# Second layer's sampling: sums by accumulating transposes on TensorE, two GpSimd products per chunk added on VectorE in SBUF, x tents in PSUM

**Profile.** One profiled execution on the slowest core, in us unless ns is written; L12 is line 12 of the kernel. 1 busy time (PEld: TensorE's weight loads), 2 busy tenths in 40 slices (PEclk: granted clock), 3 DMA queues, 4 the chain that ended last, 5 costly groups with the idle time before them and its releaser, 6 DMA issues.

```text
span 295.1 us, 2939 instructions
## 1 busy us (share of the span) xinstructions
PE 234.4 (79%) x908; PEld 134.6 (46%) x910; DVE 196.2 (66%) x476; ACT 57.0 (19%) x94; POOL 140.1 (47%) x196
## 2 busy tenths in 40 slices
PE   0959298988988789978883586889899788899990
PEld 0725096763336642224531142457578746343430
DVE  7767779979875387573309859998977144326286
ACT  1411924210001164513111000010101301310100
POOL 5300009786951509713404929999996010000560
PEclk9997969999996579999995769999999997799997
DMA  3529970000000000000166000000000000000000
GB/s 114 160 50 187 203 196 0 0 0 3 1 1 0 0 1 3 0 0 0 26 154 125 0 1 0 0 1 3 0 0 0 2 0 0 1 2 0 0 18 18
DMA packets 5759, 9.37 MB, mean 32 GB/s; under 512 B 2390, under 2 KB 2926, under 8 KB 5742
## 3 DMA queue, kind: packets, MB, share of 16 engines
q1 hardware_dynamic: 5742, 9.18, 13.3%
HBM read 7.48 MB, written 1.69 MB: 31 GB/s over the span
## 4 chain that ended last, share of the span: by engine, by line
PE 40%; DVE 30%; POOL 15%; issue 6%; ACT 5%; DMA 1%; DVEq 1%; POOLq 0%; ACTq 0%
POOL ring L265 12%; PE ps L1011 5%; PE ps L906 5%; PE ps L746 4%; PE ps L764 3%; DVE ps L1176 3%; PE ps L876 3%; DVE big L279 3%; PE ps L932 2%; DVE cm L1123 2%; DVE xn L1079 2%; PE ps L699 2%; PE ps L813 2%; DVE ring L287 2%; PE ps L727 2%
## 5 line engine op out<-in xcount | busy, mean ns | idle before, releaser
L265 POOL TENSOR_TENSOR ring<-big 128x384 f32<-128x384 f32 x72 | 59.2, 861 | 9.4 <-PE ps L906 4.6
L297 POOL TENSOR_TENSOR big<-big 128x512 f32<-128x512 f32 x30 | 32.0, 1095 | 38.6 <-ACT big L621 32.9
L906 PE MATMUL ps<-ring,ident 128*128 128x384 f32 x100 | 38.0, 523 | 10.2 <-POOL ring L265 5.7
L746 PE MATMUL ps<-ring,ident 128*128 128x192 f32 x126 | 26.4, 362 | 8.6 <-DVE ring L287 8.4
L1484 DVE TENSOR_TENSOR ps<-ps,ring 128x384 f32<-128x384 f32 x46 | 25.8, 562 | 9.6 <-PE ps L906 8.4
L906 PEld LDWEIGHTS ps<-ring,ident 128*128 128x128 f32 x100 | 19.1, 202 | 26.3 <-DVE ring L265 7.2
L746 PEld LDWEIGHTS ps<-ring,ident 128*128 128x128 f32 x126 | 22.6, 208 | 12.8 <-DVE ring L287 12.8
L433 POOL TENSOR_TENSOR rstd<-veps,mhalf 128x4 f32<-128x4 f32 x8 | 8.3, 1032 | 39.3 <-DVE veps L1075 39.2
L691 PE MATMUL ps<-zero,ident 128*128 128x512 f32 x34 | 22.7, 815 | 1.6 <-DVE big L1402 1.6
L554 POOL TENSOR_TENSOR big<-big 128x256 f32<-128x256 f32 (+1 forms) x12 | 7.6, 635 | 34.4 <-DVE big L1562 33.7
L265 DVE TENSOR_TENSOR ring<-big,ps 128x384 f32<-128x384 f32 x36 | 19.5, 546 | 0.1
(11 more groups left out here) (270 smaller groups left out, 397.5 us busy)
## 6 DMA issues: line engine op xcount, KB each, us to landing
big<-pad SPq DMA_DIRECT2D x8, 392.0 KB, 9.5
big<-pad SPq DMA_DIRECT2D x8, 240.0 KB, 5.5
w<-in_w_dram SPq DMA_DIRECT2D x2, 512.0 KB
w<-in_w_dram SPq DMA_DIRECT2D x2, 256.0 KB
pad<-img SPq DMA_DIRECT2D x8, 64.0 KB, 2.1
pad<-zero SPq DMA_DIRECT2D x1, 484.0 KB, 3.9
pad<-zero SPq DMA_DIRECT2D x1, 400.0 KB, 4.5
x<-in_x_dram SPq DMA_DIRECT2D x1, 256.0 KB, 2.6
```

The lines of the kernel that those rows point to most:

```text
L265: return eng.tensor_tensor(V(ring, 0, slot * SP, [[1, P], [NJ * C, 3], [C1, NJ * G1], [1, C1]]), bigv((py + dy) * SLAB1 + (dx + j0) * C, [ ...
L297: return eng.tensor_tensor(dst, bigv(wy * SLAB0 + wx * C, [C0, J * G0], [1, C0]), table, ALU.mult)
L746: return mm(bank(px + dx, 0, P, [1, 3 * J * G0], off=dy * J * G0), ident[:, :], ring[:, slot + 3 * px * J * G0:slot + 3 * (px + 1) * J * G ...
L906: mm(bank(1 + i % 2, 0, P, [1, SP]), ident[:, :], ring[:, slot * SP:slot * SP + SP], start=(n == 0), stop=(n == len(srcs) - 1)).then_inc(s ...
```

**Timings so far.**

- median of 3 runs: 295.47 us (294.94 to 296.95)
- profiled execution: span: 295.1 us
- busy share TensorE, VectorE, GpSimd, ScalarE: 79%, 66%, 47%, 19%
- sampling, first GpSimd product to `u_ps`: 160.6 to 234.3 us

**Task.**

```python
def _L1_conv_ref(x, w_init, b_init, w_off, b_off, w_dw, b_dw, w_pw, b_pw):
    K, G = 3, 4
    x = conv_same(x, w_init, b_init)                 # 1x1, 64 -> 64
    xg = x.reshape(B, H, W, G, 16)
    for g in range(G):
        xi = xg[:, :, :, g, :]
        offsets = conv_same(xi, w_off[g], b_off[g])  # 3x3, 18 numbers per position
        sampled = sample_with_offsets(xi, offsets, K)
        h = depthwise_same(sampled, w_dw[g], b_dw[g])  # 3x3 over 9*16 channels
        outs.append(conv_same(h, w_pw[g], b_pw[g]))    # 1x1, 144 -> 16
    return jnp.concatenate(outs, axis=-1)
```

**Patch.**

**Sampling.** The items are gone: a chunk is worked on as a whole. A term is one pixel's product for a chunk, 1152 elements in two instructions of 576 (one for each column). VectorE makes 5 terms per chunk (`S_DVE`), GpSimd 4 (`S_POOL`). VectorE adds two of GpSimd's four terms (`ADDED`) to two of its own, in SBUF, in two instructions of 576 each (L1434). The seven terms that are left (`TERMS`) are added by TensorE, as transposes that accumulate in PSUM (`transposed_sum`, nine of 128 x 128 per term), so that their sum comes out transposed, and the separate transposes are gone. ScalarE copies the three banks to SBUF as before. Elements lie in another order, in blocks of 128 across (tap, channel); a column and group's 144 elements straddle two blocks, and one table `w_u`, made by GpSimd from a larger input `w_t`, replaces `w_ua`, `w_ub` and their inputs. GpSimd's slots are now 4 of 1152 elements in `big`, VectorE's 5 in `ring`.

**Ahead of the sampling.** The x tents go to PSUM, each tent is now two instructions of 288 elements, and `pair_weights` reads one operand from PSUM. Two small instructions and one of 576 elements put `near` (no offset over one pixel in this partition) into the weights. GpSimd's L535 is gone. `flag_finish` became `largest_offset`, ahead of `pair_weights`, and the wait for the flag stays behind them.

```diff
@@ program: products
-            return eng.tensor_tensor(V(ring, 0, slot * SP, [[1, P], [NJ * C, 3], [C1, NJ * G1], [1, C1]]),
-                                     bigv((py + dy) * SLAB1 + (dx + j0) * C, [C, 3], [C1, NJ * G1], [1, C1]),
+            if who == "pool":
+                weights = bigv(AD + d * J * GP1 + j * G1, [3 * J * G1, 3], [J * G1, 3], [1, G1], [0, C1])
+            else:
+                weights = bank(0, 0, P, [3 * NJ * G1, 3], [NJ * G1, 3], [1, G1], [0, C1], off=i * K * NJ * G1 + n * G1)
+            return eng.tensor_tensor(term_slot(who, k, n * K * C, [3 * C1, 3], [C1, 3], [K * C1, G1], [1, C1]),
+                                     bigv(dy * SLAB1 + (dx + j) * C, [SLAB1, 3], [C, 3], [C1, G1], [1, C1]),
                                      weights, ALU.mult)
...
+        def x_tent1(k):
+            return bank(4, 0, P, [1, J * GP1], off=k * J * GP1)
...
+                pair = eng.tensor_tensor(dst, y_tent(dy), x_tent1(dx), ALU.mult)
@@ GpSimd
-            pool.wait_ge(sem("val1"), 1)
-            gp.tensor_scalar(ml[:, :], val1[:, :], -1.0, None, ALU.mult).then_inc(sem("neg_val1"), 1)
             pool.wait_ge(sem("slab1"), 128)
...
+            for k in range(NC * len(S_POOL)):
+                if k < len(S_POOL):
+                    pool.wait_ge(sem("pairs"), PAIRS.index(S_POOL[k]) + 1)
+                if k >= POOL_SLOTS:
+                    ci, i = divmod(k - POOL_SLOTS, len(S_POOL))
+                    if i in ADDED.values():
+                        pool.wait_ge(sem("s_dve"), NJ * (len(S_DVE) * ci + list(ADDED)[list(ADDED.values()).index(i)] + 1))
+                    else:
+                        pool.wait_ge(sem("s_pe"), SUMMED("pool", ci, OWN.index(i)))
+                for column in range(NJ):
+                    sample_product(gp, "pool", k, column).then_inc(sem("s_pool"), 1)
@@ TensorE
+            def transposed_sum(dst, columns, first, last):
+
+                return mm(dst, columns, ident[:, :], is_transpose=True, start=first, stop=last, skip_group_check=True)
...
+            for ci in range(NC):
+                if ci > 1:
+                    for part in range(TAPS_BY[-1], TAP_PARTS):
+                        taps_out(ci - 2, part)
+                for t in range(len(TERMS)):
+                    add_term(ci, t)
+                    if ci:
+                        for part in range(TAPS_BY[t], TAPS_BY[t + 1]):
+                            taps_out(ci - 1, part)
+            for part in range(TAPS_BY[-1], TAP_PARTS):
+                taps_out(NC - 2, part)
+            for part in range(TAP_PARTS):
+                last = taps_out(NC - 1, part)
+            last.then_inc(sem("u_ps"), 1)
@@ VectorE
+                    elif i in ADDED:
+                        for n in range(NJ):
+                            sample_product(v, "dve", k, n).then_inc(sem("s_own"), 1)
+                        added, done = len(ADDED) * ci + list(ADDED).index(i), len(S_POOL) * ci + ADDED[i]
+                        for n in range(NJ):
+                            dve.wait_ge(sem("s_own"), NJ * added + n + 1)
+                            dve.wait_ge(sem("s_pool"), NJ * done + n + 1)
+                            mine = term_slot("dve", k, n * K * C, [1, K * C])
+                            v.tensor_tensor(mine, mine, term_slot("pool", done, n * K * C, [1, K * C]), ALU.add
+                                            ).then_inc(sem("s_dve"), 1)
...
@@ numbers
+SP = NJ * K * C
+POOL_SLOTS, DVE_SLOTS = 4, 5
+S_DVE = (0, 1, 2, 3, 4)
+S_POOL = (5, 6, 7, 8)
 PAIRS = S_POOL + S_DVE
+ADDED = {2: 1, 4: 3}
+TERMS = ("pool", "dve", "dve", "dve", "pool", "dve", "dve")
+TAP_PARTS = 2 * NJ * G1
+TAPS_BY = (0, 0, 2, 4, 6, 8, 10, 12)
```

More of the change, by code:

```diff
@@ L125, in program @@
         flagf = sb("flagf", P, 4)
+        near = sb("near", P, 2)
         flagi = sb("flagi", 1, 4, dt=I32)
@@ L146, in program @@
         b_of = sb("b_of", 72, 1)
[L147 to L151, removed]
+        w_t = sb("w_t", P, 2 * NJ * G1 * (K + C1) + 2 * G1)
+        w_u = sb("w_u", P, 2 * NJ * G1 * K * C1)
         b_ta = sb("b_ta", P, C)
@@ L335, in _ @@
             load(b_of[:, :], "b_of", "w_of")
-            load(w_ta[:, :], "w_ta", "w_dp")
-            for hf in range(2):
-                load(w_tb[C * hf:C * hf + C, :], "w_tb", "w_dp")
+            load(w_t[:, :], "w_t", "w_dp")
             load(b_tb[C:C + 1, :], "b_pw", "w_dp")
@@ L929, in ninth_tap_out, with add_term @@
+            def add_term(ci, t):
+                who = TERMS[t]
+                if who == "pool":
+                    k = ci * len(S_POOL) + OWN[TERMS[:t].count("pool")]
+                    made, count = sem("s_pool"), NJ * k
+                else:
+                    k = ci * len(S_DVE) + TERMS[:t].count("dve")
+                    made, count = sem("s_dve"), NJ * k
+                first, last = t == 0, t == len(TERMS) - 1
                 for n in range(NJ):
-                    j = NJ * ci + n
+                    if first and ci:
+                        pe.wait_ge(sem("st"), (NJ + 1) * (ci - 1) + n + 1)
+                    pe.wait_ge(made, count + n + 1)
@@ L931, in ninth_tap_out @@
                     for g in range(G1):
-                        last = mm(bank(4 + g, 0, P, [1, K * C1], off=j * 3 * C1),
-                                  bigv(STB + ci * P, [1, P]),
-                                  w_ub[:, n, g * K * C1:(g + 1) * K * C1], start=False, stop=(j == J - 1),
-                                  skip_group_check=True)
-                return last
+                        done = transposed_sum(bank(1 + n, 0, P, [1, P], off=g * P),
+                                              term_slot(who, k, (n * G1 + g) * P, [1, P]), first and g == 0, last)
@@ new lines, in add_term, with taps_out @@
+                    if last:
+                        done.then_inc(sem("st_ps"), 1)
+                if first and ci:
+                    pe.wait_ge(sem("st"), (NJ + 1) * ci)
+                done = transposed_sum(bank(3, 0, P, [1, P]), term_slot(who, k, NJ * G1 * P, [1, P]), first, last)
+                done.then_inc(sem("s_pe"), 1)
+            def taps_out(ci, part):
+                ng, tail = part % (NJ * G1), part // (NJ * G1)
+                n, g = divmod(ng, G1)
+                j = NJ * ci + n
+                block = ng + tail
+                if part in (0, G1, TAP_PARTS - 1):
+                    pe.wait_ge(sem("st"), (NJ + 1) * ci + (1, 2, 3)[block // G1])
+                return mm(bank(4 + g, 0, P, [1, K * C1], off=j * 3 * C1), bigv(ST + (ci * 9 + block) * P, [1, P]),
+                          w_u[:, (ng * 2 + tail) * K * C1:(ng * 2 + tail + 1) * K * C1], start=(j == 0 and tail == 0),
+                          stop=(j == J - 1 and tail == 1), skip_group_check=True)
@@ L1511, in _ @@
+                sampling(general=True)
+            with dve.Else():
+                sampling(general=False)
             dve.wait_ge(sem("u_ps"), 1)
```

326 lines of the change are left out of this document (96 added, 230 removed).

**Outcome.** Run time went down by 5.0%.

The changed kernel takes 280.76 us (median of 4 runs, 278.66 to 283.78; the longest of them is in the chip's slower state and isn't in the ratio) beside 295.21 us for the kernel before on the same chip (293.10 to 296.95): a ratio of 0.950, 95% interval 0.943 to 0.958. The profiled execution has a span of 277.7 us, 17.4 less than before, where the medians differ by 14.5. The two aren't the same measure: wherever an execution has both on record, its span is 1.7 to 1.8 us under its time for the kernel before and 2.1 to 2.2 for the changed one. So the profile before, with a span of 295.1 us, is of an execution of about 296.9 us (estimate), not of the median one.

The account below looks back on a forecast made before the run. It saw GpSimd, TensorE and VectorE within 15% of each other, GpSimd busiest. `u_ps` 12.8 us earlier less 1 for the clock: 295.1 - 11.8 = 283.3 span, plus 0.4 gives 283.7 us; range 279 to 311, likeliest case 279 to 289.

Parts of the forecast that it names:

- The start: Ahead of the sampling: VectorE begins to sample at about 165.2 us, 4.3 earlier than before; GpSimd begins at 161.7.
- The reason given for the PSUM operand: In `pair_weights`: with one operand in PSUM, nine pairs no longer meet GpSimd and take 3.3 us for 7.91.
- The price of an add: VectorE's adds in the sampling: the first of a pair waits 0.6 us and takes 0.67, the second costs 1.72.
- two pairs 6.0. Sum 13.4 us per chunk: VectorE's steady part: four adds cost 6.0 us; with weights copy and ten products a chunk takes 13.4, for three chunks.
- The range's lower end: VectorE's adds in the sampling at 1.1 us in the mean: sums end at 210.6, 4.8 us less, time 279.
- TensorE's price: TensorE in the sampling: 63 transposes at 0.107 us and sixteen taps, 3.9 us, make 10.6 us per chunk.
- Under VectorE's 13.4, so hidden: Sampling: TensorE's 10.6 us per chunk hides behind VectorE's, if accumulating transposes cost like plain ones and the clock stays up.
- The clock: TensorE in the first chunk: its clock may fall once for lack of work, 0 to 2 us, taken as 1.
- Rival 1: In the sampling transposes don't hold the clock up, TensorE's work doubles: `u_ps` at 248.5, time 309.5; chance 0.31.
- Rival 2: In the sampling an accumulating transpose takes two passes, 17.4 us per chunk on TensorE: `u_ps` at 235, time 296; chance 0.05.
- Rival 3: VectorE's adds each wait for a whole GpSimd product, near 1.9 us: 289 us; upper end of the 0.61 forecast case.
- The edits taken at nothing: Making `w_u` on GpSimd, 4.8 us, hides in its 5.03 us wait; larger input `w_t`, below 1 us if uncovered.

Follow-up runs that it names:

- experiment 6: The changed kernel with `largest_offset` put behind `pair_weights` again, as before the change: 283.90 us, ratio 0.963 to the kernel before.
- experiment 5: The changed kernel with the x tents back in SBUF, so `pair_weights` has both operands there: 284.34 us, ratio 0.967 to the kernel before.

**Why the prediction was right, and where it wasn't.**

The forecast was 283.7 us, and 280.76 came. That the two are within 2.9 us is in part luck: `u_ps` came 4.0 us earlier than forecast and the stages behind it took 1.5 less, but the median lies 3.1 us above the profiled span where 0.4 was added. That 0.4 compared the span of one execution with the time of another (see the section on the result). Step by step:

- **The start** was right. First weights copy predicted at 165.2 us, measured 164.02: 0.6 of the difference is the stage's earlier start, and the load of the flag cost 0 where 0.7 was taken. GpSimd's first product predicted at 161.7, measured 161.17. **The reason given for the PSUM operand failed**: "9 x 0.36 = 3.3 for 7.91" came (3.3), but with the x tents in SBUF the nine pairs cost VectorE the same. What PSUM gains is 2.8 us of stage by another way, GpSimd's first product, which is not held off. Why the two engines alternated before and not there stays open.
- **The price of an add** was right where GpSimd works: the pairs that meet its products are 1.12 to 1.56 us and then 1.72, where 1.27 and 1.72 were taken, and chunk 0 took 12.90 us for 13.4. **The number of such adds was mis-sized**: the step "two pairs 6.0. Sum 13.4 us per chunk" was used for three chunks, and holds for one. The sixteen adds cost 17.5 us in place of 20.7, since GpSimd pauses for slots from 184 us on. The prediction knew that it "runs at most one chunk ahead, for want of slots", and didn't ask which adds would fall into those waits. The sums ended at 210.24 for 215.4: 1.2 us of that are the start, 4.0 the first three chunks, 36.2 us for 40.2. The range's lower end, adds of 1.1 us in the mean and 210.6, is what came nearest. The last chunk, 9.98 us, was as worked out (10.0).
- **TensorE's price** was right: 10.8 us per chunk for 10.6, a tap 0.123 us per pass. **"Under VectorE's 13.4, so hidden" was the step that failed.** With VectorE's chunks at 11.8, 11.6 and 10.0 us and TensorE delayed by its own waits in the first chunk and a half, TensorE is behind from 184.7 on: 8.24 us lie between VectorE's last add and `u_ps`, for 6.1 and 1 of allowance. The two differences, 5.2 us less and 1.1 more, leave `u_ps` 4.0 us earlier than the 222.5 forecast.
- **The clock** fell twice (170.8 to 174.2, 184.4 to 187.8) where one fall was reckoned with, and wasn't at 1.00 throughout from 176 us on. On the chain that is visible at 184.74: five transposes, four tap passes and nine transposes took 1.33 + 0.96 + 1.45 us. In the kernel of experiment 6 five such transposes take 0.77 at the full clock, and the others 0.49 and 0.98 here, so the fall cost 1.5 us for the 1 taken.
- **Rival 1**, at three chances in ten, is refuted by the clock's rise on transposes alone, in the changed kernel and without `keep_clock`. **Rival 2** is refuted by the same instructions' 0.107 us; its size was 2.7 us short. **Rival 3** did not come: the dearest adds are 1.72 us, and nine of the sixteen stand between 0.74 and 1.12.
- The edits taken at nothing (`w_t`, `w_u`) were not tried apart. From the start to the stage the changed kernel is 0.6 us ahead, so together they cost nothing that shows.

**What to carry to other kernels.**

When three engines are near level, a chunk's cost on each is not enough: work out which one is behind at the end, and move work by one unit in the last chunk to see it (here one add more, so one term fewer for TensorE, told it with 0.98 us). An add on a vector engine that takes work from TensorE costs TensorE twice if it makes it wait: the wait, and the clock that may fall after it; one add fewer per chunk gave 4.3 us. Where two engines block each other, an operand moved elsewhere is priced by a run with that alone undone: here the reason was wrong and the gain real. And work out how the two will be shifted against each other: of the same sixteen adds 8 were long (over 1 us) in the changed kernel, 9 in experiment 6 and 12 in experiment 5.

**What the runs showed of the hardware.**

- An fp32 transpose that accumulates in PSUM over seven to nine terms takes one pass, 0.107 to 0.109 us per 128 x 128 at the full clock, where an fp32 matmul with the identity takes two, 0.214 in all.
- Transposes alone brought the granted clock from 0.50 to 1.00 (at 166.8 us without `keep_clock`, at 174.2 in the changed kernel). The clock fell after waits of 1.61 and 0.98 us with four transposes between (at 170.8), and didn't after 2.26 and 0.98 us with four between (experiment 6).
- VectorE instructions with two operands in SBUF, back to back, held off a GpSimd product for 2.6 us (3.81 for 1.17), though the same pair of engines had alternated at 1.01 us from nearly the same starts. What decides between the two isn't shown.
- A VectorE add with two operands in SBUF lasted at most 1.24, 1.72 and 2.70 us beside GpSimd products of 288, 576 and 1152 elements, and 0.75 with GpSimd at rest.
- GpSimd's products took 0.68, 1.16 and 2.15 us for 288, 576 and 1152 elements, and followed each other by 0.64, 1.12 and 2.11 us: some 0.15 us apiece and 1.7 ns per element.
